# A recommendation tower on one core: twelve one-hot tables and 56 gathers instead of fourteen and 48, gathers issued back to back, and a new order of the last tiles

### What does this kernel compute?

```python
e = jnp.stack([tbl_0[ids[:, 0]], ..., tbl_25[ids[:, 25]]], axis=1)       # 512 x 26 x 128
combined = jnp.concatenate([dense[:, None, :], e], axis=1)               # 27 vectors a sample
interactions = jnp.einsum('bfd,bgd->bfg', combined, combined)
z = jnp.concatenate([dense, interactions[:, iu, ju]], axis=1)            # upper triangle, 351
h = jnp.concatenate([z, dense], axis=1)
h = jnp.maximum(h @ W_top1 + b_top1, 0.0)                                # 607 -> 512
h = jnp.maximum(h @ W_top2 + b_top2, 0.0)                                # 512 -> 256
y = h @ W_top3                                                           # 256 -> 1
```

### What was edited?

Tables 7 and 13 leave the list of one-hot tables and are gathered. So 12 tables of 8 chunks are looked up, with 6 pairs, and 14 tables are gathered by 56 indirect DMAs, in four groups a tile (4, 4, 4 and 2 tables). The memsets and their waits go. There are four buffers of ids, and the SBUF for it comes from the scratch tile and from `ids_row`, which now lies in `zT`. A fourth group of tile 0 is transposed behind lookup 8. In the last three tiles the fills stand later on TensorE, the lists of ScalarE and VectorE follow them, and the end of the list is in a new order.

```diff
-ONEHOT_TABLES = (0, 1, 3, 6, 8, 7, 11, 12, 14, 15, 16, 13, 18, 20)
-LARGER = (7, 13)
+ONEHOT_TABLES = (0, 1, 3, 6, 8, 11, 12, 14, 15, 16, 18, 20)
+LARGER = ()
-IDS_BUFS = 3
-PAUSE = 320
+IDS_BUFS = 4
-PAIR_SLOTS = ((4, 7), (9, 10), (0, 1), (5, 6), (8, 11), (24, 25), (3, 26))
+PAIR_SLOTS = ((4, 7), (9, 10), (0, 1), (5, 6), (8, 11), (3, 26))
-AFTER_LOOKUP = [[], [], [(0, 0)], [], [(0, 1)], [], [(0, 2)], [], [], [], [], [], [], []]
+AFTER_LOOKUP = [[], [], [(0, 0)], [], [(0, 1)], [], [(0, 2)], [], [(0, 3)], [], [], []]
-        ids_row = sb("ids_row", [1, BATCH], i32)
+        ids_row = zT[0:1, 0, :].bitcast(i32)
-        scratch = sb("scratch", [P, PAUSE])
...
                         ).then_inc(rows_in[t][g], 16)
-
-                        if pauses > 0:
-                            pool.wait_ge(paused, pauses)
-                        pool.memset(scratch[:, :], 0.0).then_inc(paused, 1)
-                        pauses += 1
...
             products_to_zT(2, 0)
             products_to_zT(2, 1)
             hidden1(1)
+            fill_to_featT(3, 1)
+            fill_to_featT(3, 3)
+            hidden1(2)
             products_to_zT(LAST, 0)
             products_to_zT(LAST, 1)
-            hidden1(2)
             hidden1(LAST)
...
             layer1(0, 2)
+            products(2, 1)
+            fill(3, 0)
             layer1(0, 3)
-            products(2, 1)
+            layer1(1, 0)
+            products(2, 2)
+            products(2, 3)
+            layer1(1, 1)
+            fill(3, 1)
+            layer2(0)
             fill(3, 2)
-            products(2, 2)
-            layer2(0)
-            products(2, 3)
-            layer1(1, 0)
-            layer1(1, 1)
+            layer1(1, 2)
+            layer1(1, 3)
+            layer1_dense(2)
+            layer1(2, 0)
+            fill(3, 3)
+            layer1(2, 1)
             products(LAST, 0)
-            layer1(1, 2)
             products(LAST, 1)
-            layer1_dense(2)
-            layer1(1, 3)
+            layer1(2, 2)
+            layer1(2, 3)
             products(LAST, 2)
-            layer1(2, 0)
             products(LAST, 3)
-            layer1(2, 1)
-            layer1(2, 2)
             layer1_dense(LAST)
-            layer1(2, 3)
             layer2(1)
+            layer2(2)
             layer1(LAST, 0)
             layer1(LAST, 1)
-            layer2(2)
             layer1(LAST, 2)
             layer1(LAST, 3)
             layer2_last(0)
```

More of the change, by code:

```diff
@@ L180, in tower @@
         ident_ready = sem("ident_ready")
-        paused = sem("paused")
         dsum_ready = sem("dsum_ready")
@@ L321, in _ @@
             pool.wait_ge(ids_in, 16)
-            pauses = 0
             for t in range(TILES):
@@ L452, in _ @@
             last_lookup_to_featT(0)
-            fill_to_featT(1, 1)
+            fill_to_featT(1, 0)
             last_lookup_to_featT(1)
+            fill_to_featT(1, 2)
             fill_to_featT(2, 0)
@@ L460, in _ @@
             products_to_zT(1, 1)
+            products_to_zT(2, 0)
+            fill_to_featT(3, 0)
             act.wait_ge(small_in, 16)
             hidden2(0)
-            fill_to_featT(3, 1)
-            products_to_zT(2, 0)
             products_to_zT(2, 1)
+            fill_to_featT(3, 2)
             products_to_zT(LAST, 0)
@@ L563, in _ @@
             last_but_one_lookup_to_featT()
-            fill_to_featT(1, 0)
-            fill_to_featT(1, 2)
+            fill_to_featT(1, 1)
+            fill_to_featT(1, 3)
             dense_weights_sum()
-            fill_to_featT(2, 1)
             products_to_zT(0, 0)
             products_to_zT(0, 1)
-            fill_to_featT(3, 0)
+            fill_to_featT(2, 1)
+            fill_to_featT(2, 3)
             products_to_zT(1, 0)
+            products_to_zT(1, 1)
             dve.wait_ge(small_in, 16)
             hidden1(0)
-            fill_to_featT(3, 2)
-            products_to_zT(1, 1)
             products_to_zT(2, 0)
@@ L732, in _ @@
             products(0, 2)
+            fill(1, 3)
             fill(2, 0)
-            fill(2, 1)
             products(0, 3)
@@ L737, in _ @@
             products(1, 0)
+            fill(2, 1)
             layer1_dense(0)
@@ L740, in _ @@
             fill(2, 2)
-            fill(3, 0)
             products(1, 2)
-            fill(3, 1)
             layer1(0, 0)
+            fill(2, 3)
             products(1, 3)
```

### Where does the old version spend its time?

The page is one execution under the profiler, slowest core; times in us unless marked ns, Lnnn a source line. Parts: engine busy times, 40 slices in busy tenths (PEclk is TensorE's granted clock), DMA queues, the critical chain, the costliest instruction groups (busy, mean ns, idle before and its releaser), DMA issues.

```text
span 119.2 us, 3691 instructions
## 1 busy us (share of the span) xinstructions
PE 107.0 (90%) x1541; PEld 87.7 (74%) x1541; DVE 87.7 (74%) x158; ACT 78.2 (66%) x149; POOL 75.2 (63%) x104
## 2 busy tenths in 40 slices
PE   0299999998979999997998989779999999999993
PEld 0077788876757786785786768669888989999971
DVE  2594999998889999999999724972367885595110
ACT  5777899999999579879376016772491692492231
POOL 2788998989899889889889988888600000000000
PEclk9999999999999999999999999999999999999999
DMA  2679987898756788786981111112100000000000
GB/s 80 182 320 389 375 163 285 186 399 278 227 132 205 191 235 301 256 216 179 311 335 30 44 44 50 50 48 50 45 5 5 5 5 0 5 0 5 0 0 1
DMA packets 6451, 16.80 MB, mean 141 GB/s; under 512 B 1570, under 2 KB 1570, under 8 KB 6308
## 3 DMA queue, kind: packets, MB, share of 16 engines
q1 hardware_dynamic: 4898, 13.43, 34.8%
q0 software_dynamic: 1536, 3.15, 10.3%
q10 hardware_dynamic: 2, 0.00, 0.0%
HBM read 16.57 MB, written 0.00 MB: 139 GB/s over the span
## 4 chain that ended last, share of the span: by engine, by line
PE 58%; DVE 19%; ACT 12%; issue 7%; DMA 1%; DVEq 0%; ACTq 0%
DVE onehot L520 12%; PE gram_ps L641 10%; PE gram_ps L604 10%; PE h_ps L666 10%; PE gram_ps L606 9%; DVE table_lo L526 5%; PE h_ps L680 5%; PE fill_ps L617 4%; PE gram_ps L666 3%; PE h_ps L656 3%; ACT table_hi L422 3%; ACT onehot L406 2%; ACT featT L349 2%; ACT featT L351 2%; PE h_ps L693 2%
## 5 line engine op out<-in xcount | busy, mean ns | idle before, releaser
L331 POOL DMA_INDIRECT gathered<-tbl,ids_sb x48 | 55.6, 1158 | 9.9 <-issue 7.7
L604 PE MATMUL gram_ps<-onehot,table_hi 128*128 128x512 f32 x116 | 48.6, 419 | 5.2 <-DVE table_lo L533 2.6
L606 PE MATMUL gram_ps<-onehot,table_lo 128*128 128x512 f32 x116 | 46.9, 404 | 0.0
L520 DVE TENSOR_SCALAR onehot<-ids_all,rowno 128x1024 fp32r<-128x1024 int32 x47 | 40.0, 908 | 0.0
L604 PEld LDWEIGHTS gram_ps<-onehot,table_hi 128*128 128x128 f32 x116 | 22.8, 196 | 14.7 <-issue 4.4
L606 PEld LDWEIGHTS gram_ps<-onehot,table_lo 128*128 128x128 f32 x116 | 22.8, 197 | 4.3
L338 POOL MEMSET scratch<- 128x320 f32 x48 | 18.9, 393 | 0.0
L526 DVE TENSOR_TENSOR table_lo<-table_sb,table_hi 128x1024 fp32r<-128x1024 f32 (+1 forms) x13 | 16.3, 1256 | 3.2 <-ACT table_hi L422 3.1
L641 PE MATMUL gram_ps<-featT 128*32 128x27 f32 x1024 | 13.3, 195 | 2.3 <-issue 1.9
L422 ACT ACTIVATE table_hi<-table_sb 128x1024 fp32r<-128x1024 f32 (+1 forms) x13 | 14.0, 1080 | 0.7 <-DMA table_sb<-tbl 0.7
L641 PEld LDWEIGHTS gram_ps<-featT 128*32 128x32 f32 x1024 | 10.9, 110 | 4.5 <-issue 3.0
(11 more groups left out here) (51 smaller groups left out, 79.0 us busy)
## 6 DMA issues: line engine op xcount, KB each, us to landing
table_sb<-tbl SPq DMA_DIRECT2D x11, 512.0 KB, 4.9
ids_all<-oh_ids SPq DMA_DIRECT2D x13, 256.0 KB, 4.4
table_sb<-tbl SPq DMA_DIRECT2D x2, 640.0 KB, 4.7
w_inter_sb<-w_inter SPq DMA_DIRECT2D x1, 1024.0 KB, 7.4
gathered<-tbl,ids_sb POOLq DMA_INDIRECT x48, 4.1
table_sb<-tbl SPq DMA_DIRECT2D x2, 256.0 KB, 2.9
w_dense_sb<-w_dense SPq DMA_DIRECT2D x1, 512.0 KB, 6.0
w_sb<-w SPq DMA_DIRECT2D x1, 512.0 KB, 8.7
```

Of the source, the lines that this page charges most:

```text
L331: pool.indirect_dma_start(out=gathered[:, t % ROW_BUFS, pos - FIRST_GATHERED, :], out_offset=None, in_=tables[table], in_offset=bass.Indir ...
L520: nc.vector.tensor_scalar(onehot[k % 2][:, c:c + 2, :], ids_all[:, k % IDS_BUFS, :, :], row_number(rowno, k, c + 1), None, ALU.is_equal).t ...
L604: nc.tensor.matmul(lookup_ps(k), table_hi[k % SPLIT_BUFS][:, rows], onehot[k % 2][:, c, :], start=(c == 0), stop=False)
L606: last = nc.tensor.matmul(lookup_ps(k), table_lo[k % SPLIT_BUFS][:, rows], onehot[k % 2][:, c, :], start=False, stop=(c == row_chunks(k) - 1))
```

### How fast was the old version?

| | |
|---|---|
| median of 3 runs | 121.83 us (120.11 to 122.32) |
| the profiled execution, its own time | 121.05 us |
| span of its instructions | 119.2 us |
| TensorE busy | 107.0 us, 90% of the span |
| VectorE busy | 87.7 us, 74% |
| ScalarE busy | 78.2 us, 66% |
| GpSimd busy | 75.2 us, 63% |
| moved by DMA | 16.80 MB |

### What was predicted before the run?

TensorE bounds the kernel (busy 107.0 of 119.2 us), with VectorE and GpSimd nearly full during lookups. Lookups 58.5 + rest 51.5 = 110.0 us span; with 1.85 outside it 111.9, and 0.8 to the median: forecast 112.3 us, range 109.5 to 119.5.

### Did it help?

Run time went down by 5.9%.

| | before | after |
|---|---|---|
| median of runs | 121.88 us (120.11 to 122.32, 4) | 114.09 us (113.07 to 114.53, 4) |
| profiled execution | 121.05 us | 113.85 us |
| its span | 119.2 us | 112.0 us |
| granted clock of TensorE | 1.00 | 0.985 |

The ratio is 0.941, with an interval of 0.930 to 0.953. Ratios and their intervals leave out runs that are more than 1.5% above the fastest of the same kernel; medians keep them, so the two can say slightly different things. A second measurement of the same two kernels gave 113.82 us (6 runs) and 0.935 (0.928 to 0.941). The forecast was 112.3 us, with 110.5 to 114 as its own bounds: one median lies just above them, the other just inside.

A forecast was written before the change was run, and what follows sets the result against it.

The forecast's parts named there:

- Two tables fewer, -9.35: Lookup stage: 20 chunks at 0.468 us leave TensorE, all on the path; two added transposes cost +0.27 us.
- What the memsets cost: Lookup stage: memsets cost VectorE some 7.9 us; without them compares take 0.74 us and VectorE stops being the bound after 35 us.
- One wait of 2.0 us at table 6: Lookup stage: TensorE waits 2.0 us behind ScalarE's high part, where 0.60 stood; waits in all shrink from 3.75 to 2.0.
- Gathers unpaced, +0.4 early on: Start of the kernel: more early gathers may delay table 1's load, between 0 and +1 us, taken as +0.4.
- Lookups end at 58.5: Lookup stage: 24.90 + 8 x 3.74 + 1.04 + 0.27 + 2.0 + 0.4 = 58.5 us instead of 68.96.
- The rest takes 51.5: TensorE after the lookups: 50.2 us before, +1.3 for transposes and re-ordered tail; two odd product waits kept at 1.9, +-1.9.
- Rows in time: Gathers: 1.38 us each while VectorE is full, 1.0 later; rows land by 82, fill(3, 3) asks at about 89.
- Ids at nothing: ScalarE's waits for ids: four buffers instead of three gain between -0.5 and 0 us, taken as 0.
- Rows late in part: Rival, chance 0.14: unpaced gathers keep a period of 1.5 to 1.65 us, so last rows land late: 115 to 123 us.
- Slow loads: Rival, chance 0.10: gathers keep DMA engines full until 30 us, late tables stall TensorE: 115 to 117 us.
- Tables hidden anyway: Rival, chance 0.06: ScalarE's chain sets the lookup stage, at most a third of 9.35 us is won: 118 to 121 us.
- Gathers taking VectorE's port: Rival, chance 0.10, lookup stage: each of 40 gathers costs a compare 0.44 us, as a memset does: 126.6 us.

The follow-up runs named there:

- second profile: The kernel after, unchanged, measured once more as yardstick of the last session: 113.82 us (6 runs), ratio 0.935 to the kernel before; span 111.9 us.
- old order: Kernel after with tile 3's fills, products and layers in the order of the kernel before: 116.32 us, then 115.85 us, ratio 0.954.
- the fastest version: Kernel after with VectorE making all masks of tables 3 and 5, where ScalarE made two chunks of each: 108.22 us, ratio 0.893.

### Why was the prediction right, and where it wasn't?

The prediction said 112.3 us, faster; measured 114.09 and 113.82. Point by point:

- **Two tables fewer, -9.35.** Right, but not because TensorE's busy time fell by 9.4 us (107.0 to 97.6): that sum also holds eight transposes more (about 1.0), the stretch at the lower clock (1.6) and the sooner end of table 0's slow pace. The stage is the better check. From the first matmul of table 4 on, the forecast's terms give 8 x 3.74 + 1.04 + 0.27 + 2.0 = 33.2 us. The second profile has 33.0 (24.87 to 57.90), the first 34.6 (25.40 to 60.02), of which 1.6 are the clock.
- **What the memsets cost.** Compares were to take 0.74 us and take 0.759 (0.756 in the second run); with memsets put back 0.913. Right in size. The prediction's thought that VectorE would then stop being the bound, and ScalarE become it, is what the runs show: without memsets nothing is won up to 35 us, and the wait at table 6 goes when ScalarE is relieved.
- **One wait of 2.0 us at table 6.** Measured 1.99, and 1.94 in the second run. Right in place, cause and size, though both ends moved: ScalarE's high part started at 32.47 (31.91 in the second run), where 0.2 us before 32.12 was forecast, and TensorE came to the wait later too.
- **Gathers unpaced, +0.4 early on.** Table 1 started 0.44 us later in the first profile (13.12 for 12.68), but 0.08 sooner in the second (12.60), and holding the gathers back didn't bring its high part forward. The agreement in size was luck, and nothing shows the cause that was given for it.
- **Lookups end at 58.5.** 60.0 in the first profile, 57.9 in the second. The step that failed is "so the lookup stage ends at 58.5", which kept TensorE's clock at 1.00 throughout. Behind the 2.0 us wait seven matmuls stood 2.99 us apart (36.46 to 39.45) where at the upper level they take 1.60, and those at both ends add 0.2: 1.6 us lost. The wait itself isn't enough for it, since the second run had the same wait and no fall: of seven profiles with a wait of 1.94 to 1.99 us at table 6, three had such a stretch behind it.
- **The rest takes 51.5.** 52.0 and 54.0. The term mis-sized is the two odd waits without a releaser, kept at 1.9 and given +-1.9: they were 2.5 and 4.1, the latter just beyond the bound, and 0.3 to 4.2 over all runs. This term and the clock make the 2 us by which both profiled spans (112.0 and 111.9) exceed the 110.0 of the sum, mostly the clock in the first profile and the odd waits in the second. The fall of the clock doesn't explain the first median, though: the profiled run that had it took 113.85 us, and the three others, all at a mean clock of 1.00, took 113.07, 114.34 and 114.53. The wait before layer1(1, 0), 0.4, was not seen; the one before the last tile was 0.43 for 0.55.
- **Rows in time.** The first 40 gathers start from 2.91 to 56.68: 1.38 us each, as forecast. The last 16 start 1.28 us apart (58.01 to 77.19) where 1.0 was forecast: the step that failed is "1.0 later", which took the gather of 0.94 us but not the 0.30 us that pass between two. fill(3, 3) asked at 91.5, at least 6.8 us after the last row landed (77.2 + 7.5 = 84.7), so it cost nothing.
- **Ids at nothing.** The fourth buffer was taken at 0, between -0.5 and 0. Going back to three cost 0.7 to 1.4 us, beyond that bound, but with overlapping intervals.

The rivals. Rows late in part: no wait for a gather in any run without memsets; with them a fill waited 3.6 us, so the mechanism exists and the pace decides it. Slow loads: the wait for table loads is 0.7 us as before. Tables hidden anyway: the stage ends 9 us sooner, and 11 in the profile without the fall of the clock. Gathers taking VectorE's port: excluded by 56 unpaced gathers beside compares of 0.759 us.

On that last point the Trainium skill (SBUF — State Buffer, "SBUF: two separate sides") describes an exclusive lock held for a whole instruction. For memsets the runs agree: taking them out and putting them in moves the mean compare from 0.908 to 0.756 and from 0.759 to 0.913. For the gather itself they disagree in one direction: VectorE isn't held back by it. In the other direction there is a wait, but not for longer than one instruction: a gather waits for the end of the compare or low part then running, and then compares run on beside it. One example is the longest gather of the kernel after: it started at 50.71 beside a low part that ran from 50.43 to 51.65, and took 1.76 us; 51.65 + 0.82 = 52.47, which is its end.

### What carries over to other kernels?

Before you take work off the engine that is full, look at who is second: here freeing VectorE of 7 us gave 2.5, because ScalarE's chain stood right behind it, and moving two chunks of one table from ScalarE to the newly free VectorE gave some 4 us more. Split the gain by undoing each half in turn: the whole was worth 7 to 8 us, the memsets alone 2.5 and the rest alone 1.7. And profile the same kernel twice before explaining a microsecond: two profiles with spans of 112.0 and 111.9 us had lost it in different places.

### What was not expected of the hardware?

- **The clock falls in one run and not in another.** Granted clock 0.53 from 36.4 to 40.0 us in the first profile, matmuls 0.43 us apart, after TensorE had waited 2.0 us; 1.00 after the same wait in the second. The run with only table 3 moved had such a stretch around 60 us, behind a wait of 1.66 us in the products; the kernel after had a wait of 1.55 us there in its second profile, and no fall.
- **Waits that no semaphore explains.** They stand in streams of small products (L636), up to 2.2 us each, and often at the same instruction of the program: 1.74 us at 78.21 here, after 59 of 64 products, and 0.85 us at 79.10 after 59 of 64 with the old order. The profile has a queue of its own for instructions (q8), 12 packets in every run. In the trace of the kernel after one such packet starts within 75.0 to 75.3, as this window of its DMAs shows:

```profile
q8 instruction: 1, 0.02, 33.4%
```

  TensorE resumes at 78.21. The second profile has the same pair, a packet within 74 to 75 and a wait that ends at 77.56; but other packets have no wait behind them. That is a correlation: it would fit TensorE running out of loaded instructions, but no run changed that alone, so it stays open. It matters, since the sum of these waits went from 0.3 us (the fastest version) to 4.2.
- **A gather's pace.** The shortest takes 0.94 us, and 0.30 us pass before the next starts (16.8 us in 55 gaps), while VectorE is full as well as later.
